# Last expert blocks in one list of 14, pad rows stored earlier, and a rank step of fewer products

**Profile.** How to read it: one execution, slowest core, us unless ns; L and a number is a source line. 1 busy time by engine, 2 the same in 40 slices (tenths; PEclk the granted TensorE clock), 3 DMA queues, 4 the chain that set the end, 5 groups by cost and what they waited for, 6 DMA issues and landing times.

```text
span 2567.8 us, 51781 instructions
## 1 busy us (share of the span) xinstructions
PE 2345.0 (91%) x15899; PEld 2215.1 (86%) x15899; DVE 2180.6 (85%) x7361; ACT 1395.1 (54%) x3381; POOL 1415.8 (55%) x1471
## 2 busy tenths in 40 slices
PE   3588999999999999999999999999999999996772
PEld 2477889999999999999999999999999999995662
DVE  4688999999999999999999999999999998863441
ACT  0455456656665655665655665665566655543441
POOL 1133336555555565666655555565566655665565
PEclk9589999999999999999999999999999999998885
DMA  5455456666666666666666666666666664456761
GB/s 173 145 176 183 158 171 172 180 176 176 171 168 182 169 171 178 174 175 176 176 177 175 175 164 179 180 165 174 178 174 182 168 179 125 110 120 179 187 174 27
DMA packets 349432, 426.36 MB, mean 166 GB/s; under 512 B 58737, under 2 KB 313282, under 8 KB 335590
## 3 DMA queue, kind: packets, MB, share of 16 engines
q1 hardware_dynamic: 256604, 355.15, 43.4%
q0 software_dynamic: 86688, 65.95, 16.5%
q10 hardware_dynamic: 5866, 1.95, 0.3%
HBM read 330.99 MB, written 96.11 MB: 166 GB/s over the span
## 4 chain that ended last, share of the span: by engine, by line
PE 46%; DVE 30%; issue 9%; DMA 6%; POOL 4%; ACT 2%; SPq 1%; ACTq 1%; DVEq 0%; POOLq 0%
PE gu L1493 17%; PE misc L1493 14%; PE acc L1493 12%; DVE pooled L1089 4%; DMA out_dram<-y,idx 4%; DVE conv L1118 3%; DVE hid L1281 3%; POOL out_dram L800 2%; DVE res L1287 2%; PE misc L1515 2%; DMA ring<-in_x_dram 2%; POOL out_dram L763 2%; PE misc L1595 2%; DVE gsc L1223 1%; DVE stats L1099 1%
## 5 line engine op out<-in xcount | busy, mean ns | idle before, releaser
L763 POOL DMA_INDIRECT out_dram<-y,idx x360 | 586.7, 1630 | 175.5 <-issue 108.9
L748 POOL DMA_INDIRECT expert_rows<-xnf,pos x384 | 385.8, 1005 | 178.8 <-issue 113.5
L1493 PE MATMUL acc<-dnw,hid 128*108 128x192 f32 x2304 | 441.5, 330 | 0.0
L1089 DVE TENSOR_REDUCE pooled<-ring 128x28 f32<-128x448 f32 x672 | 396.4, 610 | 44.0 <-DMA ring<-in_x_dram 42.7
L725 POOL TENSOR_TENSOR rstd<-rstd,power 108x3 f32<-108x3 f32 x128 | 142.8, 1116 | 523.4 <-DVE negm L1107 523.4
L1493 PEld LDWEIGHTS acc<-dnw,hid 128*108 128x108 f32 x2304 | 367.2, 174 | 6.5
L1118 DVE SCALAR_TENSOR_TENSOR conv<-xin,taps,conv 128x324 f32<-128x324 f32 x576 | 324.3, 563 | 15.7
L1493 PE MATMUL gu<-mlpA_hi,upA_hi 128*128 128x324 f32 x768 | 284.6, 371 | 0.3
L1493 PE MATMUL misc<-actw,conv 128*108 128x224 f32 x1152 | 244.9, 359 | 7.2 <-ACT conv L897 5.7
L1493 PE MATMUL gu<-mlpC,upC_lo 128*128 128x324 f32 x768 | 239.3, 312 | 0.0
L1493 PE MATMUL gu<-mlpA_hi,upA_lo 128*128 128x324 f32 x768 | 238.9, 311 | 0.0
(11 more groups left out here) (291 smaller groups left out, 6289.4 us busy)
## 6 DMA issues: line engine op xcount, KB each, us to landing
ring<-in_x_dram SPq DMA_DIRECT2D x1344, 112.0 KB
wb<-expert_weights SPq DMA_DIRECT2D x105, 1152.0 KB, 6.3
rows<-expert_rows SPq DMA_DIRECT2D x93, 330.8 KB
out_dram<-res SPq DMA_DIRECT2D x64, 243.0 KB
out_dram<-y,idx POOLq DMA_INDIRECT x420
expert_weights<-wb SPq DMA_DIRECT2D x8, 768.0 KB, 8.3
expert_rows<-xnf,pos POOLq DMA_INDIRECT x384, 3.3
h<-in_txt_dram SPq DMA_DIRECT2D x64, 81.0 KB
```

The lines of the kernel that those rows point to most:

```text
L748: pool.indirect_dma_start(xs[:, :], bass.IndirectOffsetOnAxis(ap=pos[0:TM, q.z, b, 3 * r + m:3 * r + m + 1], axis=0), xnf[0:TM, q.z, b, m, ...
L763: pool.indirect_dma_start(out_rows, bass.IndirectOffsetOnAxis(ap=idx[0:TM, j.z, n, t:t + 1], axis=0), y[0:TM, p, t, :], None, compute_op=A ...
L1089: dve.tensor_reduce(pooled[:, tile, 2 * G * j:2 * G * (j + 1)], ring[:, c % RING, :].rearrange("p (t k) -> p t k", k=PATCH), AX_X, ALU.add ...
L1493: return nc.tensor.matmul(dst, w, m, start=start, stop=stop)
```

**Starting point.**

| | us |
|---|---|
| median of 3 runs | 2566.71 |
| lowest, highest | 2566.53, 2571.87 |
| the profiled execution | 2569.51 |
| its span | 2567.8 |

**Reference program.**

```python
h = tok(x, channel_weights)            # 64 images of 12x224x224, 16x16 patches summed, -> [64, 196, 192]
h = concatenate([h, txt], axis=1)      # + 128 text rows: L = 324 tokens of D = 192 per image
h = h + mixer(layernorm(h))            # projections, causal conv, a scan over the tokens, projections
z = layernorm(h)
probs = softmax(z @ router_w)          # 8 experts
gates, idx = top_k(probs, 2)
gates = gates / sum(gates)
expert_out[e] = (silu(z @ w_gate[e]) * (z @ w_up[e])) @ w_down[e]     # 192 -> 192 -> 192
routed = sum over the two experts of a token of gate * expert_out[e]
shared = silu(z @ ws_gate) * (z @ ws_up) @ ws_down                    # 192 -> 768 -> 192
alpha = sigmoid(z @ sg_w + sg_b)
out = h + alpha * shared + (1 - alpha) * routed
```

**Change tried.**

- The seven full entries and the eight parts become one list of 14 table entries. VectorE works out in the last pair's table steps which experts have a part and at which place of the list it stands (`PARTS`, `BEFORE`, `part_slot`); GpSimd stores these entries right behind the last pair's table store. Unused entries point at a block of dummy rows. Every entry's weights are found by the table, and the list is loaded once.
- SyncE stores the pad rows (`store_pads`) once the rows of the last group and the weights of its first block have been issued, and not after the fourth of the last blocks. The table and the first rows of the last blocks are loaded behind the whole pipeline order, and not right behind the weights of the last group's first block.
- The rank step's prefix products: `hot` gets a fourth part of zeros, so that one product by `upper` covers the totals' columns too, and three products by `ones`, over 24, 16 and 8 columns, take the place of six of 8 columns each. The step has 7 products and had 10, in each of 64 steps.

In the part of the diff that is left out, buffers and constants are added, the memory for the table grows to 144 entries, and its unused entries are initialised.

```diff
@@ -136,12 +136,11 @@
     CAP = TOK + BLK
     WX = 2304
     LAST_FULL = 3 * NG
-    PART = LAST_FULL + 7
-    TAIL_BLOCKS = 7 + NE
-    TRASH = PART + NE
-    TABLE = 128
+    TAIL_BLOCKS = 7 + NE - 1
+    TRASH = LAST_FULL + TAIL_BLOCKS
+    TABLE = 144
     assert 3 * TM == L and L - IMG == txt.shape[1] and C == 12 and 4 * TM == BLK and 2 * TOK == 3 * NP * BLK and NE == 8
-    assert TRASH + 16 <= TABLE and w_gate.shape[2] == D
+    assert TRASH + 32 <= TABLE and w_gate.shape[2] == D
     x_rows = x.rearrange("b c h w -> (b c) h w")
     out_rows = out.rearrange("b l d -> (b l) d")
@@ -536,15 +537,16 @@
             def store_constants():
                 sp.wait_ge(s_initc, 3)
-                sp.dma_start(table[:, :], eb[:, 0, 0:4]).then_inc(s_init, 16)
+                sp.dma_start(table[0:LAST_FULL, :], eb[0:LAST_FULL, 0, 0:4]).then_inc(s_init, 16)
+                sp.dma_start(table[LAST_FULL:TABLE, :], eb[0:TABLE - LAST_FULL, 0, 4:8]).then_inc(s_init, 16)
                 for k in range(2):
                     at = NE * CAP + BLK * k
                     sp.dma_start(xs[at:at + BLK, :].rearrange("(p j) d -> p j d", j=4), rows[k][0:TM, :, :]).then_inc(s_init, 16)
-            def load_tail_table(first, count, at, done):
-                src = table[first:first + count, :].rearrange("(o a) b -> o (a b)", o=1)
-                sp.dma_start(tbt[0:1, 4 * at:4 * (at + count)], src.bitcast(U32)).then_inc(done, 16)
-                sp.dma_start(ebt[0:TM, 4 * at:4 * (at + count)], src.broadcast_to([TM, 4 * count])).then_inc(done, 16)
+            def load_tail_table():
+                src = table[LAST_FULL:LAST_FULL + TAIL_BLOCKS, :].rearrange("(o a) b -> o (a b)", o=1)
+                sp.dma_start(tbt[0:1, :], src.bitcast(U32)).then_inc(s_tbt, 16)
+                sp.dma_start(ebt[0:TM, :], src.broadcast_to([TM, 4 * TAIL_BLOCKS])).then_inc(s_tbt, 16)
             def tail_rows_load(t):
                 k = t % TAIL_ROWS
@@ -570,19 +572,25 @@
                 if t >= 4:
                     sp.wait_ge(s_add, 64 * (LAST_FULL + t - 4))
-                if t < 7:
-                    at = sp.value_load(tbt[0:1, 4 * t + 1:4 * t + 2], min_val=0, max_val=(NE - 1) * P)
-                    src = wx[bass.ds(at, P), :]
-                else:
-                    src = wx[P * (t - 7):P * (t - 6), :]
-                sp.dma_start(wb[t % 3][:, :].bitcast(F32), src).then_inc(s_wts[t % 3], 16)
+                at = sp.value_load(tbt[0:1, 4 * t + 1:4 * t + 2], min_val=0, max_val=(NE - 1) * P)
+                sp.dma_start(wb[t % 3][:, :].bitcast(F32), wx[bass.ds(at, P), :]).then_inc(s_wts[t % 3], 16)
+
+            def store_pads():
+
+                sp.wait_ge(s_padu, 1)
+                for e in range(NE):
+                    at = sp.value_load(padu[0:1, e:e + 1], min_val=0, max_val=NE * CAP - BLK)
+                    sp.dma_start(xs[bass.ds(at, BLK), :], xs[NE * CAP + BLK:NE * CAP + 2 * BLK, :]).then_inc(s_pad, 16)
             def first_tail_loads():
-                load_tail_table(LAST_FULL, 7, 0, s_tbt)
+                sp.wait_ge(s_tabd, 16 * NP)
+                sp.wait_ge(s_part_stored, 16)
+                load_tail_table()
                 for z in range(2):
                     for b in range(2):
                         sp.wait_ge(s_scat[z][b], 96 * (NP // 2))
                 sp.wait_ge(s_tbt, 32)
+                sp.wait_ge(s_pad, 16 * NE)
                 for t in range(4):
                     tail_rows_load(t)
@@ -627,31 +635,27 @@
                         load_rows(q, b)
                     elif name == "wts":
                         load_weights(q, b)
-                        if (q.c, b) == (NG - 1, 0):
-                            first_tail_loads()
                     else:
                         raise AssertionError(name)
-
+                    if name in ("rows", "wts") and q.c == NG - 1:
+                        group_loads.add((name, b))
+                        if {("rows", 0), ("rows", 1), ("rows", 2), ("wts", 0)} <= group_loads and not begun:
+                            begun.append(True)
+                            store_pads()
+
+            group_loads, begun = set(), []
             for c in range(RING):
                 load_chunk(Index(None, 0), c)
             iterations(SP_STEPS, iteration)
+            first_tail_loads()
             for t in range(4):
                 tail_weights_load(t)
                 if t < 3:
                     tail_rows_load(4 + t)
-            sp.wait_ge(s_padu, 1)
-            for e in range(NE):
-                at = sp.value_load(padu[0:1, e:e + 1], min_val=0, max_val=NE * CAP - BLK)
-                sp.dma_start(xs[bass.ds(at, BLK), :], xs[NE * CAP + BLK:NE * CAP + 2 * BLK, :]).then_inc(s_pad, 16)
-            sp.wait_ge(s_tabd, 16 * (NP + 1))
-            load_tail_table(PART, NE, 7, s_ptbt)
             for t in range(4, TAIL_BLOCKS):
                 tail_weights_load(t)
-                if t == 4:
-                    sp.wait_ge(s_ptbt, 32)
-                    sp.wait_ge(s_pad, 16 * NE)
                 if t + 3 < TAIL_BLOCKS:
                     tail_rows_load(t + 3)
             for b in range(2):
@@ -751,9 +762,14 @@
             def store_table(q):
                 wait_first(pool, (s_ent, q.at(1, 1)))
                 if q.m is None:
-                    pool.wait_ge(s_init, 48)
+                    pool.wait_ge(s_init, 64)
                 pool.indirect_dma_start(table[:, :], bass.IndirectOffsetOnAxis(ap=slot[:, 0:1], axis=0), ent[:, :], None
                                         ).then_inc(s_tabd, 16)
+
+            def store_parts():
+                pool.wait_ge(s_left, 5)
+                pool.indirect_dma_start(table[:, :], bass.IndirectOffsetOnAxis(ap=part_slot[:, 0:1], axis=0), part_ent[:, :], None
+                                        ).then_inc(s_part_stored, 16)
             def add_block(j, n):
                 stored = j.plus(2).at(16, 16)
@@ -780,9 +796,9 @@
                         scatter(q, b)
                     elif name == "tscat":
                         store_table(q)
+                        if q.m is None and q.c == NP - 1:
+                            store_parts()
                     elif name == "badd":
-                        if (q.c, b) == (NG - 1, 0):
-                            store_table(Index(None, NP))
                         add_block(q, b)
                     else:
                         raise AssertionError(name)
@@ -1254,12 +1270,24 @@
             def table_1(q):
                 wait(dve, s_pos, q.at(2, 2))
                 dve.tensor_tensor(cc(VALID), cc(REM), cc(THR), ALU.is_ge)
-                dve.tensor_scalar(cc(T1), cc(REM), float(BLK), None, ALU.is_ge).then_inc(s_valid, 1)
+                ins = dve.tensor_scalar(cc(T1), cc(REM), float(BLK), None, ALU.is_ge)
+                if q.m is None and q.c == NP - 1:
+
+                    ins.then_inc(s_left, 1)
+                    dve.wait_ge(s_left, 1)
+                    dve.scalar_tensor_tensor(cc(LEFT), cc(REM), float(2 * BLK), cc(T1), ALU.is_ge, ALU.add).then_inc(s_left, 1)
+                    dve.wait_ge(s_left, 2)
+                    dve.scalar_tensor_tensor(cc(LEFT), cc(LEFT), float(-BLK), cc(REM), ALU.mult, ALU.add).then_inc(s_left, 1)
+                    dve.wait_ge(s_left, 3)
+                    ins = dve.tensor_tensor(cc(PARTS), cc(LEFT), cc(LIMIT), ALU.is_ge)
+                ins.then_inc(s_valid, 1)
             def table_2(q):
                 counts = bank("tab")
                 wait(dve, s_tabd, q.at(16))
                 wait(dve, s_job["tab"], q.at(1, 1))
+                if q.m is None and q.c == NP - 1:
+                    dve.tensor_copy(cc(BEFORE), counts[0:16, 2:3])
                 dve.scalar_tensor_tensor(cc(T2), counts[0:16, 0:1], cc(DONE), cc(TRS), ALU.add, ALU.subtract)
                 dve.scalar_tensor_tensor(cc(T1), cc(REM), float(2 * BLK), cc(T1), ALU.is_ge, ALU.add)
                 dve.tensor_tensor(ent[:, 0:1].bitcast(U32), cc(RBASE), cc(K432), ALU.add).then_inc(s_tabc, 1)
@@ -1270,10 +1298,11 @@
                 dve.scalar_tensor_tensor(cc(REM), cc(T1), float(-BLK), cc(REM), ALU.mult, ALU.add).then_inc(s_ent, 1)
             def table_of_parts():
-                dve.wait_ge(s_tabd, 16 * NP)
                 dve.wait_ge(s_ent, NP)
-                dve.tensor_tensor(ent[:, 0:1].bitcast(U32), cc(RBASE), cc(K432), ALU.add)
-                dve.tensor_scalar(slot[:, :], cc(PF), 1.0, float(PART), ALU.mult, ALU.add).then_inc(s_ent, 1)
+                dve.tensor_tensor(part_ent[:, 0:1].bitcast(U32), cc(RBASE), cc(K432), ALU.add)
+                dve.scalar_tensor_tensor(cc(T2), cc(BEFORE), cc(DONE), cc(SPARE), ALU.add, ALU.subtract).then_inc(s_left, 1)
+                dve.wait_ge(s_left, 4)
+                dve.scalar_tensor_tensor(part_slot[:, :], cc(T2), cc(PARTS), cc(SPARE), ALU.mult, ALU.add).then_inc(s_left, 1)
             def hidden(q, u):
                 wait(dve, s_u, q.at(SU, u + 1))
```

(45 more changed lines are left out.)

**Forecast.** TensorE was taken to bound the steady loop, and the adds to out_dram the end behind about 2340 us. Terms of -10.3, -8, -6, -7.5 and +6 us summed to -25.8 us: 2541 us, between 2528 and 2554.

**After the run.** Run time stayed within half a per cent, down by 0.45%.

| | before, us | after, us |
|---|---|---|
| median | 2567.52 (12 runs) | 2555.53 (12 runs) |
| lowest, highest | 2561.35, 2571.87 | 2549.66, 2559.84 |
| the profiled execution | 2569.51 | 2549.66 |
| its span | 2567.8 | 2547.9 |

The ratio is 0.9955, with a 95% interval of 0.9943 to 0.9966: 11.6 us less (8.7 to 14.6). The forecast was 2541 us, between 2528 and 2554. The way was right; the gain was less than half of the 25.8 us that the sum gave. The two profiled executions differ by 19.9 us of span, because the one of after is the shortest of its twelve and the one of before is among the longer ones. What is read from them is therefore read in stretches, and beside a second trace of the changed kernel.

What follows compares the result with a forecast made beforehand.

Steps and rivals of the forecast that it cites:

- The way: Sign of the whole kernel's change: faster with chance 0.95, same 0.03, slower 0.02.
- the gain of the rank step: Rank step in the loop: three fewer products in each of 64 steps, 12 us of TensorE, 8 counted.
- what the moved loads and pads give back: Last group: pads ahead of last result store, weights and last-block loads; row loads meet weight loads: +6 us.
- one pace of the adds: Adds to out_dram at the end: 14 blocks instead of 15, one pace less, -10.3 us.
- The step on the rows of the last group: Last group: its rows no longer wait behind the first last-block loads and go at 2323 or somewhat before, -6 us.
- The step on the late pad stores: Last blocks: the eight pad stores leave 2392.93, where two blocks' adds landed in 7.39 and 7.49 us, not 3.69; -7.5 us.
- way to the other side: Early pads delay weights, first rows and adds, the table's chain delays the start, rank gains nothing: about 2572 us; slower 0.02.
- its store: Store of the part entries on GpSimd: about 1 us, where GpSimd then waits anyway.

Runs made afterwards that it cites:

- two others with its order of loads: The kernel before with the new rank products alone, 2563.93 us (ratio 0.9988), and the kernel before without its last part block, 2555.93 us (ratio 0.9959).

**Why the prediction had the way right and the size wrong.**

The forecast was 25.8 us less and 11.6 us were measured. Two steps of it were too good: the gain of the rank step, and what the moved loads and pads give back.

**The main cause of the measured gain is the missing block.** The forecast counted one pace of the adds, 10.3 us, for 14 blocks instead of 15. With a block left out of the kernel before and nothing else changed, the time fell by 10.5 us (7.2 to 13.9), against 11.6 us for the whole change. The adds into the output in DRAM go block by block, each block's four behind the landing of the last ones, 10.2 us a block before and after. From the first add of block 93, the third of the last blocks, to the end of the span, four traces of kernels with 15 last blocks took 138.5 to 141.1 us and four with 14 took 127.4 to 128.7. This step held.

**The first wrong step: TensorE's saved time was taken for the loop's time.** The forecast counted 12 us for three products fewer in each of 64 rank steps and kept 8 of them, because TensorE was busy 71.24 us of 72 in a steady stretch. With the new rank products put alone into the kernel before, the time fell by 3.1 us (0.8 to 5.1). Two terms were mis-sized. The first is the price of a product: the forecast shared out the 0.37 us from the first of the six products to the next group, some 0.063 us each. But they start 0.05 us apart, and the rest is 0.12 us behind the last one, which three products have as well. So a step saves 0.15 us and not 0.19: 9.6 us in all. (The Trainium skill, "TensorE: Matmul & The Clock Gate", section "Back-to-back issue gap", gives one figure, some 60 cycles at the fast clock, for a single product of any width from 1 to 64 columns. The trace agrees that the width does not count: products of 24, 16 and 8 columns start 0.05 us apart as those of 8 columns do. The distance itself is twice as long here, where every product has a weight load of its own.)

The second is the share of it that the loop gets: of these 9.6 us about a third shortened the kernel (0.8 to 5.1 us of them by the interval). In the steady stretch TensorE's busy time fell from 71.24 to 71.05 us, VectorE's stayed at 68. The chain that ended last, followed back over the whole span of the kernel before, goes through both:

```profile
PE 46%; DVE 30%; issue 9%; DMA 6%; POOL 4%; ACT 2%; SPq 1%; ACTq 1%; DVEq 0%; POOLq 0%
```

A share of 99% for TensorE did not mean that its every saved us is a us of the kernel. Which wait took the rest was not isolated.

**The step on the rows of the last group held.** The forecast said that these rows would come 6 us sooner, once the loads for the last blocks no longer stood ahead of them. TensorE's wait for them fell from 10.47 to 3.42 us (4.32 in a second trace), and the adds of block 86 (of the pipeline's 90, the first that this reaches) began 24.2 us behind the last pair's table store and not 30.7.

**The step on the late pad stores nearly held.** The forecast was 7.5 us, two landings of some 7.4 us that would go back to 3.7. The steps from block 90's first add to block 91's and on to block 92's, 14.0 and 14.2 us before, took 11.0 and 10.5 us in one trace of the changed kernel and 12.6 and 10.7 in the other: 5 to 7 us.

**The second wrong step: what comes back was put at 6 us, and was more.** In the early place the eight pad stores stood ahead of the weights of the last group's second and third block, in one queue. The adds of block 86 landed in 10.09 us (10.63 in the second trace) and not 3.72, those of block 87 in 8.95 (9.53) and not 3.65. The steps from block 86 to 87 and from 87 to 88 grew by 6.4 and 5.2 us in one trace and by 7.0 and 5.7 in the other. The step behind them, 17.3 us in the trace before and 14.0 in two others with its order of loads, gave 0 to 3.7 us of that back. From block 86 to block 89 it is 37.8 us before (34.6 and 39.2 in those two others) and 46.0 and 46.8 in the changed kernel: 8 to 9 us came back, 7 to 12 by the other two traces. So moving the loads and the pads, forecast at -7.5 us net, gave little: with the loads of the last blocks moved alone the kernel gained 1.3 us (-0.8 to 3.6), with the pads moved alone 1.3 us (-1.0 to 3.6). A late stall that is merely moved was the forecast's own way to the other side, and it is what happened to these two parts. (The 2572 us given for that way are more than its terms: 10.3, 6 and 7.5 us less and twice 10 us more make 3.8 us less, some 2563 us.)

**What made it cost so much is in part the place in the queue.** SyncE issues its transfers one after another, and eight pad stores took it 9.83 us. Before, the weights were issued 0.7 us ahead of block 86's first add (2339.55 and 2340.27); in the changed kernel 5.2 us behind it (2336.76 and 2331.57), so that pads, result store, weights and adds all met. TensorE then waited 4.47 us for the weights, but the time was not lost there: the next result behind this wait was written from 2352.59 us on, its adds began at 2363.63, when the adds before had landed, and from block 86 to block 90 the chain that ended last holds nothing but GpSimd's adds, the short pauses between them and their landings. With the pads put behind those weights and behind the result store, and everything else as changed, the weights were issued 0.7 us ahead of that add again, the adds of block 86 landed in 3.75 us, the step was 10.3 us, and the kernel took 2547.08 us, 20.8 us (17.5 to 24.4) less than before. The Trainium skill, "DMA: Bandwidth & Descriptors", section "Queues, rings and completion order", says that each DMA engine takes turns between the queues it has work for, by packet, and that descriptors of one queue are consumed in order on each engine. The trace is in line with both: these two weight loads landed 8.9 us after their issue with the pads ahead of them in SyncE's queue (median; 8.2 in the second trace) and 5.1 us in the kernel before and with the pads behind them, and GpSimd's adds, in another queue, landed late as well.

**The sum again, by what was measured:** -10.5 (block), -3.1 (rank), -1.3 (loads), -1.3 (pads) make -16.2 us; the change measured -11.6 and, a second time, -13.9 us. The intervals of the parts, some 2 to 3 us each, cover the difference. The new table code was not run alone. The forecast put its store at 1 us in a place where GpSimd waits anyway; it took 1.2 us (2308.55 to 2309.74), and block 86 began 24.2 to 24.5 us behind the first table store in three traces with it, and 22.9 us in the one trace with the moved loads and without it. So it was probably not hidden.

**What to carry to other kernels.**

Where small dependent transfers set the pace, a bulk copy costs what they are delayed by, where it runs beside them. Moving it pays only into a stretch in which it delays them less; the mean DMA share does not tell that, the issue times of its neighbours and of the small transfers do. Here the housekeeping copies did best behind the last weights and the result store of the pipeline. An engine's wait for a late load is no proof that the load is what costs: look whether the chain that ended last goes through that wait. And an engine that is 99% busy beside one at 94% is not the measure of what its saved time is worth: here it was about a third.

**What the runs showed of the hardware that was not expected.**

- The landing of the last of a block's four adds, 83 KB of rows each (108x192 in FP32), varied from 3.6 to 12.7 us with what SyncE's queue carried at the time: 3.7 us in the steady end, where one block's weights and rows are loaded beside each block; 10.1 us beside the pads and two sets of weights; 12.7 us beside the rows and three sets of weights for the first blocks of the list.
- Products with the same 108x108 BF16 weights started 0.05 us apart, whether they had 8, 16 or 24 columns, and 0.12 us passed from the last of them to the first product with other weights (108x16).
